# The last tile's head norm as one power on GpSimd instead of a root, a reciprocal and a Newton step

## The diff under test

`roots_b` moves from the ScalarE program to the GpSimd program, and computes u2 to the power -0.5 over 128 partitions and 16 columns in one instruction. It stands there between `keys(7)` and `biased_x(8)`. VectorE loses `head_norms`, its five instructions on 16 columns; `scaled_b` waits for GpSimd instead. `root_table`, a load of the root's table that was placed before `tanh(3)` in ScalarE's order, is deleted. `mhalf` is a tile of -0.5 that the kernel has already.

```diff
+            def roots_b():                     # GpSimd's program
+                pool.wait_ge(b_sum, 1)
+                pool.tensor_tensor(r2[:], u2[:], mhalf[:], ALU.pow).then_inc(b_root, 1)
...
             keys(7)
+            roots_b()
             biased_x(8)
...
-            def root_table():                  # ScalarE's program
-                act.preload_act_table(ACT.Sqrt)
-
-            def roots_b():
-                act.wait_ge(b_sum, 1)
-                act.activation(root[:], u2[:], ACT.Sqrt).then_inc(b_root, 1)
...
             gelu(2, 3)
-            root_table()
             tanh(3)
...
             squares_b()
-            roots_b()
             hi_z(8)
...
-            def head_norms():                  # VectorE's program
-
+            def scaled_b():
                 dve.wait_ge(b_root, 1)
-                dve.reciprocal(r1[:], root[:]).then_inc(b_newton, 1)
-                dve.wait_ge(b_newton, 1)
-                dve.tensor_tensor(r2[:], r1[:], r1[:], ALU.mult).then_inc(b_newton, 1)
-                dve.wait_ge(b_newton, 2)
-                dve.tensor_tensor(r2[:], r2[:], u2[:], ALU.mult).then_inc(b_newton, 1)
-                dve.wait_ge(b_newton, 3)
-                dve.tensor_scalar(r2[:], r2[:], -0.5, 1.5, ALU.mult, ALU.add).then_inc(b_newton, 1)
-                dve.wait_ge(b_newton, 4)
-                dve.tensor_tensor(r2[:], r2[:], r1[:], ALU.mult).then_inc(b_newton, 1)
-
-            def scaled_b():
-                dve.wait_ge(b_newton, 5)
                 dve.tensor_tensor(z2.rearrange("p (h d) -> p h d", d=DH), TA[:, 0:D].rearrange("p (h d) -> p h d", d=DH),
                                   r2[:].unsqueeze(2).to_broadcast([P, HEADS, DH]), ALU.mult).then_inc(a_z2, 1)
```

More of the change, by code:

```diff
@@ L166, in build @@
         r2m = sb("r2m", [P, 1])
-        root = sb("root", [P, HEADS])
-        r1 = sb("r1", [P, HEADS])
         z_hi = sb("z_hi", [P, D], F32R)
@@ L268, in build @@
             sem("k_proj"), sem("k_f"), sem("k_prod"), sem("k_G"))
-        b_v, b_vcopy, b_turn, b_qT, b_kT, b_sbd, b_inter, b_sq, b_red, b_sum, b_root, b_newton = (
+        b_v, b_vcopy, b_turn, b_qT, b_kT, b_sbd, b_inter, b_sq, b_red, b_sum, b_root = (
             sem("b_v"), sem("b_vcopy"), sem("b_turn"), sem("b_qT"), sem("b_kT"), sem("b_sbd"),
-            sem("b_inter"), sem("b_sq"), sem("b_red"), sem("b_sum"), sem("b_root"), sem("b_newton"))
+            sem("b_inter"), sem("b_sq"), sem("b_red"), sem("b_sum"), sem("b_root"))
         ident = c[:, C_ID:C_ID + P]
@@ L1867, in _ @@
             head_sums()
-            head_norms()
             scaled_b()
```

## The program it belongs to

```python
x = x + attn_a(layernorm(x))   # decayed linear attention, chunks of 128, ternary weights, rms norms
x = x + ffn(layernorm(x))      # router, top 2 of 8 experts, gelu, mixture, out_w
x = x + attn_b(layernorm(x))   # 16 heads of 16, causal linear attention, norm of each head
x = x + ffn(layernorm(x))
```

```python
o = (inter + intra).reshape(B, H, L, dk)                     # H = 16 heads, dk = 16
o = o * jax.lax.rsqrt(jnp.mean(o * o, axis=-1, keepdims=True) + EPS) * norm_w
```

## Baseline

| | |
|---|---|
| measured time | 219.65 us, median of 3 runs (219.06 to 220.93) |
| profiled execution | 220.48 us; span of its slowest core (core 6) 218.6 us |
| spans of the other seven cores | 213.8 to 215.0 us |
| TensorE matmul busy | 195.9 us, 90% |
| VectorE busy | 157.2 us, 72% |
| ScalarE busy | 89.1 us, 41% |
| GpSimd busy | 61.2 us, 28% |
| mean granted TensorE clock | 0.974 on core 6, 0.989 to 0.992 on the others |

### Its profile

The page is one execution under the profiler, slowest core; times in us unless marked ns, Lnnn a source line. Parts: engine busy times, 40 slices in busy tenths (PEclk is TensorE's granted clock), DMA queues, the critical chain, the costliest instruction groups (busy, mean ns, idle before and its releaser), DMA issues.

```text
span 218.6 us, 4483 instructions; the slowest of 8 cores (213.8 to 218.6 us)
## 1 busy us (share of the span) xinstructions
PE 195.9 (90%) x1616; PEld 171.5 (78%) x1616; DVE 157.2 (72%) x437; ACT 89.1 (41%) x208; POOL 61.2 (28%) x89
## 2 busy tenths in 40 slices
PE   0889898989988999999989999999999979996893
PEld 0879787968876878888868788888888859995782
DVE  4477669466799787996877799889797586435372
ACT  2356491655476652542761242314324141130340
POOL 1012583557543502407003224033040141101000
PEclk9999999996799999999999999999999999998899
DMA  5899930000000000000000000000000000000000
GB/s 162 236 283 331 313 139 3 0 0 3 0 1 3 0 1 3 0 3 0 3 1 0 4 0 3 0 0 3 1 0 3 0 0 3 0 0 0 3 1 24
DMA packets 3957, 8.38 MB, mean 38 GB/s; under 512 B 480, under 2 KB 1760, under 8 KB 3680
## 3 DMA queue, kind: packets, MB, share of 16 engines
q1 hardware_dynamic: 3936, 8.10, 12.2%
HBM read 7.96 MB, written 0.13 MB: 37 GB/s over the span
## 4 chain that ended last, share of the span: by engine, by line
PE 48%; issue 19%; DVE 15%; POOL 7%; ACT 5%; DMA 3%; SPq 1%; DVEq 0%; POOLq 0%; ACTq 0%
PE EX L1034 10%; PE S L931 5%; PE KB L1073 5%; DMA wproj_f<-in_wproj 3%; DVE wout_f L1517 3%; PE TA L953 3%; PE S L829 2%; PE TF L1052 2%; PE TF L833 2%; PE EX L866 2%; PE S L842 2%; DVE pr L1415 2%; PE TA L966 2%; PE TA L995 1%; PE GB L1117 1%
## 5 line engine op out<-in xcount | busy, mean ns | idle before, releaser
L1517 DVE SCALAR_TENSOR_TENSOR wout_f<-hb,gates,wout_f 128x256 f32<-128x256 f32 x63 | 31.4, 498 | 2.8 <-ACT hb L620 0.6
L620 ACT ACTIVATE hb<-EX 128x512 f32<-128x512 f32 x36 | 21.4, 598 | 28.9 <-PE EX L1034 28.7
L1034 PE MATMUL EX<-we_hi,x_hi 128*128 128x512 f32 x72 | 29.9, 416 | 0.0
L1034 PE MATMUL EX<-we_hi,x_lo 128*128 128x512 f32 x72 | 28.5, 396 | 0.0
L1034 PE MATMUL EX<-we_lo,x_hi 128*128 128x512 f32 x72 | 28.5, 395 | 0.0
L1415 DVE TENSOR_TENSOR pr<-S,decay 128x1024 f32<-128x1024 f32 x16 | 19.5, 1217 | 2.4 <-PE S L931 2.4
L369 POOL TENSOR_TENSOR r2m<-u,mhalf 128x1 f32<-128x1 f32 x8 | 4.5, 557 | 58.1 <-DVE u L1422 58.1
L931 PE MATMUL S<-qT,kT 32*128 32x128 f32 x256 | 19.5, 292 | 0.7 <-DVE state_a L1403 0.7
L931 PEld LDWEIGHTS S<-qT,kT 32*128 32x128 f32 x256 | 16.3, 194 | 3.4 <-issue 1.6
L1073 PE MATMUL KB<-wb_hi,h_hi 128*128 128x256 f32 x50 | 14.9, 297 | 1.6 <-DVE h_lo L1551 1.6
L1034 PEld LDWEIGHTS EX<-we_hi,x_lo 128*128 128x128 f32 x72 | 13.5, 188 | 3.2
(11 more groups left out here) (241 smaller groups left out, 496.0 us busy)
## 6 DMA issues: line engine op xcount, KB each, us to landing
we_f<-in_wexp SPq DMA_DIRECT2D x2, 1024.0 KB, 16.3
xs<-in_x SPq DMA_DIRECT2D x1, 896.0 KB, 11.2
wqkv_f<-in_wqkv SPq DMA_DIRECT2D x2, 384.0 KB, 3.8
rw<-in_rows SPq DMA_DIRECT2D x1, 644.0 KB, 15.5
sbd<-in_wlast SPq DMA_DIRECT2D x2, 256.0 KB, 9.7
kT<-in_wlast SPq DMA_DIRECT2D x2, 256.0 KB, 10.9
c<-in_cst SPq DMA_DIRECT2D x1, 330.5 KB, 7.3
wproj_f<-in_wproj SPq DMA_DIRECT2D x1, 256.0 KB, 7.5
```

The costliest lines, as they stand in the source:

```text
L620: act.activation(hb[:, g, :], EX[:, g % 2, :], ACT.Gelu_apprx_tanh).then_inc(f_gelu, 1)
L1034: last = pe.matmul(EX[:, g % 2, :], h[:, P * k:P * k + P], w[:, k, group(g)], start=(k == 0 and i == 0), stop=(k == KH - 1 and i == 2))
L1517: dve.scalar_tensor_tensor(out=acc[:, e % 2, :], in0=h, scalar=gates[:, e:e + 1], in1=acc[:, (e + 1) % 2, :], op0=ALU.mult, op1=ALU.add).t ...
```

## Timing with the edit

Run time went up by 1.3%.

The changed kernel takes 221.89 us (median of 10 runs, 220.18 to 222.76) against 219.18 us for the kernel before on the same chip: 2.71 us more. The ratio is 1.0129, with a 95% interval of 1.0093 to 1.0165.

The account below looks back on a forecast made before the run. The prediction took the tail as serial, each engine waiting for the last, and TensorE as the busy engine in the middle. It summed 219.65 + 3.1 - 0.6 = 222.1 us, range 219.7 to 224.0.

Parts of the forecast that it names:

- a longer tail: Between u2 and the scaled heads, 2.03 us become 5.1 us with the power and about 0.1 us hand-over: plus 3.1.
- a gain in the middle: Around 107.65 us ScalarE is freed of table loads; TensorE, busy there, waited 0.56 us for h_lo: minus 0.6 us.
- the power at 5.0 us: In the tail, one power over 16 columns: 2.8 us by flat slope, 6.0 by steep; 5.0 taken, nearer the steep.
- the last table loads give nothing: The load before the last gelu was hidden behind waits: no gain; the root's remaining load sat inside the tail's 2.03 us.
- The low clock of the tail: TensorE's longer idle time in the tail may stretch the low clock there; nothing was put down for it.
- The way to the other side: Power at 2.8 us, tail losing only 0.9 us, VectorE's 0.96 us all given back: 219.6 us, no slower than before.

Follow-up runs that it names:

- parts measured alone: Changed kernel with the root's table load put back before tanh(3): 221.26 us, ratio 1.0086; kernel before with only that load deleted: 218.46 us, ratio 0.9960.

## Looking back

### Why the prediction's number was right, and two of its steps were not

**The main cause of the 2.7 us was not in it.** The prediction summed a longer tail and a gain in the middle: 219.65 + 3.1 - 0.6 = 222.1 us; 221.89 was measured. That the number was met is luck: with its two terms as measured, 1.0 us lost in the tail and 1.0 gained in the middle, the sum gives 219.6 us, just below its range of 219.7 to 224.0. What made the kernel slower is its start, the loads of the first 10 us above all. In the changed kernel one core of each pair of neighbours has its loads starved: from 5 to 10 us the DMA engines of cores 1, 3, 4 and 7 move 80 to 95 GB/s, at a busy share up to 0.93, where all cores of the kernel before move 205 to 259. VectorE of core 4 waits 4.66 us for the projection weights, that of its neighbour core 5 waits 1.07. The four late cores are 2.9 us behind the others on average at 16 us, and 4.9 us at 49 us, by the starts of GpSimd's first power of attention a and of its first power of the rms norm that follows. The later core of a pair ends at 218.8 us on average (215.7 before), the earlier one at 214.4 (214.2 before), and the time is set by the slowest of eight.

**It hangs on the program as a whole, not on the rewritten stretch.** With the power replaced by a product, which takes 2.7 us less, the later core of a pair still ended 3.7 us behind the earlier one. With one load of the root's table added behind ScalarE's last instruction, the changed kernel's ratio to the kernel before fell from 1.0129 to 1.0043, and the gap in a pair from 4.5 to 2.1 us; with three harmless instructions in the same place the ratio was 1.0157. The slowest core averaged 218.0 us with the table, 219.9 without, 217.1 before. So about 1.9 of the 2.8 us by which the slowest core fell behind come and go with the root's table. The rest, 0.9 us, stays open. It is not the length of what was rewritten, since the 1.0 us lost and the 1.0 us gained cancel; two cores of the profiled execution with the table added were still starved, at 125 and 149 GB/s, and they were its two slowest.

That it is the root's table, and not any table load or the number of them, was not shown. The kernel before with its table load in the middle deleted, which still loads the root's table later, had a gap of only 1.8 us over ten runs, yet three starved cores (105 to 150 GB/s) in its profiled execution. Why a table load shifts the early loads was not shown either. That it changes where something lies in memory is a guess; no run here looked at addresses.

The Trainium skill ("HBM Reference", Specifications) has the two cores of a pair share one memory domain. That agrees with a loser in each pair here, and no other way of pairing the cores gives as wide a gap as 4.5 us (the widest of the 104 others gives 4.1, and their mean is 3.1). It also states about 358 GB/s for each core when both stream; the starved cores had 80 to 95 and their neighbours 231 to 246, so equal halves are not what these 5 us show.

**The step that failed: the power at 5.0 us.** The prediction stretched powers over 1, 3 and 4 columns (0.56, 0.86, 1.66 us) to 16 columns, with more weight on the steep slope from 1 to 4 than on the flat one from 1 to 3. The power over 16 columns took 2.91 us on all eight cores. That is within 0.1 us of the flat slope's 2.8. The term was predicted as +3.1 us and measured as +1.0. The groups by shape after:

```profile
L383 POOL TENSOR_TENSOR r<-u,mhalf 128x16 f32<-128x16 f32 x1 | 2.9, 2907 | 4.2 <-DVE u L1606 4.2
L329 POOL TENSOR_TENSOR rs_a<-var_a,mhalf 128x4 f32<-128x4 f32 x1 | 1.7, 1656 | 4.3 <-DVE var_a L1378 4.3
L329 POOL TENSOR_TENSOR rs_a<-var_a,mhalf 128x3 f32<-128x3 f32 x1 | 0.9, 862 | 6.6 <-DVE var_a L1378 6.6
```

Three columns cost 0.86 us, one more costs 0.79, and the next twelve 1.25 together: the cost of this operation is not a line, and the jump between 3 and 4 was no slope.

**The step that was under-sized: 0.6 us given back in the middle.** The prediction counted only TensorE's 0.56 us of waiting behind the deleted table load, as TensorE is the busy engine there. The mechanism was right: the tanh, the gates and h_lo behind them (what TensorE's next products read) waited for table loads. But VectorE's whole 0.96 us came back and not TensorE's 0.56 alone: the stretch from the fourth to the fifth power of the rms norm went from 17.2 to 16.2 us on every core, and nothing took it away later. With the table load deleted alone the kernel took 218.46 us, a ratio of 0.9960. The Trainium skill ("ScalarE: Activation LUTs", What ACT_TABLE_LOAD costs) gives about 1283 ns for any table load; the loads in this trace take 1.28 us, and three stood in a row here for one that was written.

**The forecast that the last table loads give nothing** held: the one before the last gelu was hidden, the one before the root was covered by the 2.03 us that the prediction counted for the old norm. From the scaled heads to the end the eight cores averaged 21.1 us before and 21.2 after.

**The low clock of the tail** was put at nothing. The means bear that out nearly: from u2 to the end the eight cores averaged 23.2 us before and 24.2 after, 1.1 more, of which the power is 1.0. It does differ between cores. In the changed kernel core 1, with its clock never low, took 23.2 us; core 4, at the 1.2 GHz level (granted 0.50) from 200 to 203 us, took 25.1. Four more calls of ones products in TensorE's gap left the mean tail at 24.4 us and the time at 221.77 us.

**The way to the other side** that the prediction named, a power at the flat slope and all of VectorE's wait given back, is what happened, and it would give 219.6 us. It gave 221.89 because of the start. With a load of the root's table added at the end, the kernel comes close to it: 219.92 us, a ratio of 1.0043.

### What to carry to other kernels

Ahead of any story about the stage that was changed, list the span of every core and a milestone near the start: a kernel whose slow cores are late at 16 us has not been slowed at 195. With eight cores loading the same weights the time is that of the unluckiest, so compare earlier and later cores of each pair apart, over many runs. And when an operation or a table vanishes from a program, test the whole with the vanished thing put back where it does no work; parts measured alone (0.86% and -0.40% here) that do not add up to the whole (1.29%) are a sign that something else moved, once the difference is clear of the noise.

### What the hardware showed that was not expected

- A table load that nothing uses, placed last, narrowed the gap between neighbouring cores' spans from 4.5 to 2.1 us, though it runs at 210 us and the gap opens in the first 49. Eight kernels fall in two groups by whether they load the root's table: gaps of 1.6 to 2.1 us with it, 3.3 to 4.5 without. The cause behind the grouping is open.
- DMA engines can be busy 0.93 of the time and move 95 GB/s, while the neighbour's move 231 with 0.82.
- GpSimd's power over 128 partitions takes 0.56, 0.86, 1.66 and 2.91 us for 1, 3, 4 and 16 columns.
- One written table load cost three: the root's at 107.65 us, one for the tanh at 108.94 and one for the gelu behind it at 110.73, though no load stands between tanh and gelu anywhere else in this kernel.
